# Projection: the four pairs of scores of a step in two groups instead of three

## The edit

In each step the scores of pairs 0 and 1 are both made between q and k, none between k and v, and pairs 2 and 3 in the middle of v's six matmuls, between its two halves of the depth. The matmuls, their number and the waits of each score are the same.

```diff
-            def product(s, kind):
+            def product(s, kind, ks):
                 i = 3 * s.j + kind
-                wait(pe, full_ready, s.proj(kind) - 2)
-                n = 0
-                for k in range(KD):
-                    for a, c in ((0, 0), (0, 1), (1, 0)):
+                if ks[0] == 0:
+                    wait(pe, full_ready, s.proj(kind) - 2)
+                for k in ks:
+                    for n, (a, c) in enumerate(((0, 0), (0, 1), (1, 0))):
...
-                        ins = nc.tensor.matmul(ps_p[i % 2][:], lhs, rhs, start=n == 0, stop=n == 3 * KD - 1)
-                        n += 1
-                ins.then_inc(proj_done, 1)
+                        ins = nc.tensor.matmul(ps_p[i % 2][:], lhs, rhs, start=k == 0 and n == 0, stop=k == KD - 1 and n == 2)
+                if ks[-1] == KD - 1:
+                    ins.then_inc(proj_done, 1)
...
-                product(s, 0)
+                product(s, 0, (0, 1))
                 if begun:
-                    score(s.before(), 0)
+                    for t in (0, 1):
+                        score(s.before(), t)
                 if s.j == 0:
                     pe.wait_ge(ct_ready, s.b + 1)
-                product(s, 1)
-                if begun:
-                    score(s.before(), 1)
+                product(s, 1, (0, 1))
                 if s.j == 1 and not s.first:
                     turn_maxima(s.b - 1, 1 - s.i)
-                product(s, 2)
+                product(s, 2, (0,))
                 if begun:
                     for t in (2, 3):
                         score(s.before(), t)
+                product(s, 2, (1,))
```

## The computation

```python
q = (queries @ Wq.T + bq).reshape(b, nq, H, D_K).transpose(0, 2, 1, 3)   # queries = layernorm(x)
k = (keys @ Wk.T + bk).reshape(b, nk, H, D_K).transpose(0, 2, 1, 3)      # keys = values = context
v = (values @ Wv.T + bv).reshape(b, nk, H, D_V).transpose(0, 2, 1, 3)
a = jnp.einsum('bhqd,bhkd->bhqk', q, k) / jnp.sqrt(jnp.float32(D_K))
mn = jax.nn.softmax(jnp.log(jnp.clip(g, 1e-06, None)) + a, axis=-1)
```

## The kernel as it stood

| what | value |
|---|---|
| median of 3 runs | 2472.3 us (2470.97 to 2474.34) |
| the profiled execution, its own time | 2465.41 us |
| its span | 2463.8 us, 49155 instructions |
| mean granted clock | 0.954 of full speed |
| TensorE matmuls busy | 2168.2 us, 88% |
| VectorE busy | 1928.1 us, 78% |
| ScalarE busy | 1306.3 us, 53% |
| GpSimd busy | 966.2 us, 39% |

### One profiled run, no edit

How to read it: one execution, slowest core, us unless ns; L and a number is a source line. 1 busy time by engine, 2 the same in 40 slices (tenths; PEclk the granted TensorE clock), 3 DMA queues, 4 the chain that set the end, 5 groups by cost and what they waited for, 6 DMA issues and landing times. The chain is left out here.

```text
span 2463.8 us, 49155 instructions
## 1 busy us (share of the span) xinstructions
PE 2168.2 (88%) x16782; PEld 1615.0 (66%) x16782; DVE 1928.1 (78%) x2720; ACT 1306.3 (53%) x1503; POOL 966.2 (39%) x959
## 2 busy tenths in 40 slices
PE   2599999966999999999999999998499299999997
PEld 2356555545666666666666666666277299999997
DVE  6478777755988888788888878898265379999997
ACT  3233333317766666566675656673055266666663
POOL 2122222212333333233333223341136367777777
PEclk8799999988999999999999999999699699999998
DMA  5333333345666666556666656663301577878773
GB/s 147 92 146 129 137 144 138 129 140 143 165 157 163 148 162 158 142 149 153 150 165 156 157 130 156 161 157 86 104 32 69 161 222 219 221 220 221 214 221 94
DMA packets 372102, 373.18 MB, mean 151 GB/s; under 512 B 75771, under 2 KB 335611, under 8 KB 371899
## 3 DMA queue, kind: packets, MB, share of 16 engines
q1 hardware_dynamic: 345080, 350.49, 50.3%
q0 software_dynamic: 22624, 20.26, 4.6%
q10 hardware_dynamic: 4224, 0.07, 0.1%
HBM read 221.23 MB, written 83.40 MB: 124 GB/s over the span
## 5 line engine op out<-in xcount | busy, mean ns | idle before, releaser
L934 ACT ACTIVATE att_prob<-att_ps_s 128x1024 f32<-128x1024 f32 x256 | 256.3, 1024 | 358.4 <-DVE att_prob L1045 283.2
L1023 DVE SCALAR_TENSOR_TENSOR att_prob<-att_ps_g,att_prob 128x512 f32<-128x512 f32 x512 | 328.5, 682 | 99.3 <-PE att_ps_g L1158 96.5
L470 DVE TENSOR_REDUCE prj_top<-prj_ps_s 128x2 f32<-128x1024 f32 x256 | 301.0, 1217 | 96.5 <-PE prj_ps_s L582 96.5
L863 POOL TENSOR_TENSOR att_dist<-att_cm,centre 128x256 f32<-128x256 f32 x128 | 88.7, 713 | 633.2 <-DVE att_turn L1010 395.2
L1172 PE MATMUL att_ps_v<-att_prob,att_v 128*64 128x256 f32 x2048 | 284.5, 400 | 4.1 <-DVE att_acc L1032 4.1
L1158 PEld LDWEIGHTS att_ps_g<-att_wide,att_raw 64*128 64x128 f32 x4096 | 272.4, 190 | 14.3
L1158 PE MATMUL att_ps_g<-att_wide,att_raw 64*128 64x128 f32 x4096 | 273.5, 274 | 0.0
L1138 PE MATMUL att_ps_s<-att_q,att_k 64*128 64x256 f32 x2048 | 266.9, 380 | 0.0
L1045 DVE TENSOR_TENSOR att_prob<-att_prob 128x1024 f32<-128x1024 f32 x192 | 244.3, 1273 | 0.0
L1822 ACT ACTIVATE ex_hid<-ex_ps_h,ex_b 128x256 f32<-128x256 f32 x312 | 148.4, 476 | 170.9 <-PE ex_ps_h L1890 155.0
L1138 PEld LDWEIGHTS att_ps_s<-att_q,att_k 64*128 64x128 f32 x2048 | 197.9, 190 | 25.0
(11 more groups left out here) (270 smaller groups left out, 4948.9 us busy)
## 6 DMA issues: line engine op xcount, KB each, us to landing
ex_w<-in_w SPq DMA_DIRECT2D x78, 1024.0 KB, 5.7
att_raw<-att_feat SPq DMA_DIRECT2D x512, 128.0 KB, 3.3
att_k<-k_rows SPq DMA_DIRECT2D x64, 512.0 KB, 6.5
att_v<-v_rows SPq DMA_DIRECT2D x64, 512.0 KB, 5.4
q_rows<-prj_q_full SPq DMA_DIRECT2D x32, 512.0 KB, 2.7
k_rows<-prj_k_full SPq DMA_DIRECT2D x32, 512.0 KB, 3.5
v_rows<-prj_v_full SPq DMA_DIRECT2D x32, 512.0 KB, 4.4
att_q<-q_rows SPq DMA_DIRECT2D x16, 1024.0 KB
```

Of the source, the lines that this page charges most:

```text
L470: nc.vector.tensor_reduce(top[s.i][:, t, 2 * s.j:2 * s.j + 2], ps_s[t % 2][:], op=ALU.max, axis=AX).then_inc(max_done, 1)
L934: nc.scalar.activation(out, ps_s[q % 2][:].rearrange("p e (a s) -> p e a s", a=2), ACT.Exp).then_inc(exp_done, 1)
L1023: nc.vector.scalar_tensor_tensor(out=p, in0=ps_g[:, e, :].rearrange("p (h n) -> p h n", h=H), scalar=GEO_MIN, in1=p, op0=ALU.max, op1=ALU. ...
```

## Forecast, written ahead of the run

TensorE was taken to bound the projection: a step of 6.32 - 0.40 = 5.92 us saves 25 us over 63 steps, less 7 us of stalls in eight batches, so 18 us gained: 2454 us, between 2447 and 2464.

## Measured

Faster: a run takes 1.0% less time than it did.

| what | before | after |
|---|---|---|
| median of 4 runs | 2472.97 us (2470.97 to 2474.34) | 2447.49 us (2444.05 to 2449.71) |
| ratio | | 0.9896, 95% interval 0.9879 to 0.9914 |
| the profiled execution, its own time | 2465.41 us | 2448.66 us |
| its span | 2463.8 us | 2447.1 us |

The change gains 25.5 us, 1.0%. The two profiled spans differ by 16.7 us only, because the profiled execution of before was quick behind the projection: from the projection's end to the experts' first instruction (532.5 to 1947.1 us of the span) it took 1414.6 us, the one after (507.4 to 1929.7 us) 1422.3 us, and the profiled executions of the four experiments 1422.0 to 1423.1 us. The medians are therefore compared, and the traces stage by stage.

What follows compares the result with a forecast made beforehand.

Steps and rivals of the forecast that it cites:

- A group costs about 0.40 us beyond its work: TensorE in the projection: each switch to scores costs 0.40 us extra, three times a step; two groups make 5.92 us.
- TensorE sets the pace and VectorE has 0.6 us of slack in each half: Projection step: VectorE needs 2.35 us for two maxima, TensorE's half is 2.96 us, leaving 0.6 us of slack.
- the detours: VectorE's moments (step 3), normalization (step 4) and low rows (step 6), behind the second group's maxima; part of 7 us given back.
- q's eviction: TensorE's wait for it in the projection, 0.93 us a batch before, was to shrink to 0.65 us.
- the moments: VectorE detour in step 3, 1.76 us long, making pair 3 wait for its buffer; stall estimated at 0.35 us.
- the normalization: VectorE detour in step 4, just behind the second group's maxima; stall estimated at 0.6 us.
- the low rows: VectorE detour in step 6, just behind the second group's maxima; stall estimated at 0.4 us.
- the three stalls on VectorE: TensorE's stalls from moments, normalization and low rows in steps 3, 4 and 6, estimated at 0.35, 0.6 and 0.4 us.
- The strongest way to the other side: Projection: two pairs need both score buffers, every group waits for VectorE; step 6.4 us, 2477 us; slower given 0.05.
- The handover: Between VectorE's maxima and TensorE's groups: estimated 0.85 us, which with maxima of 2.35 us makes 3.2 us.

## Looking back

### Why the prediction came out right in direction and a little short in size

**The main cause.** The kernel became 25.5 us faster because TensorE changes between full-row product matmuls and half-row score matmuls two times there and back in a step instead of three, and each time there and back costs it 0.40 us. The step went from 6.32 to 5.91 us, 0.41 us over 63 steps is 25.8 us, and the projection ended 25.1 us earlier in the trace. That it is the change of rows, and not the waits, is shown by a pair of runs in which the scores were multiplied over all 128 rows: two groups and three groups then had the same step, 6.05 and 6.07 us, with 0.23 us from every matmul to the next. That it goes by the number of groups is shown by a run with each of the four pairs alone: 6.69 us a step, 2486.3 us.

The Trainium skill, in TensorEngine Tiling (Array Packing), section Key Properties, says that changing the tiling mode, not just the tile, drains TensorE. The traces here agree: around a group of two pairs with half rows the weight load stands idle for 0.36 to 0.37 us, once before the group and once behind it, and with full rows, in a usual step, it does not. Within a group, where only the half of the rows changes, a pair still takes 0.23 us.

**A group costs about 0.40 us beyond its work.** This was read from the distances between starts, 1.60 us for six matmuls and 0.43 and 0.66 us for groups of one and two pairs. Right: the measured change of a step is 0.41 us. The prediction put it down to the switch without having shown it; the runs with the scores over full rows did. It put 0.20 us of it on the way into the group; the starts show 0.10 there (0.33 us instead of 0.23) and 0.10 behind the first product matmul after the group, with the same sum.

**TensorE sets the pace and VectorE has 0.6 us of slack in each half.** Right as idle time: VectorE idles 0.59 to 0.60 us before each two maxima, and TensorE's halves are 2.96 us. But this is not the delay that TensorE can bear. Two maxima end 0.54 + 2.36 = 2.90 us behind their group's start, and the second one's buffer is wanted 2.96 + 0.23 = 3.19 us behind it; a waiting score starts about 0.05 us after the maxima (279.25 after 279.20 in the rows below). That leaves about 0.24 us.

**The step that failed: VectorE's and ScalarE's side work, the detours, costs TensorE about 1 us a batch more than before, 7 us in all.** What a batch adds to its usual steps grew by 0.09 us, from 2.68 to 2.77. Both sides of this difference were off. After the change the stalls were estimated at 2.0 us a batch (0.65 for q's eviction, then 0.35, 0.6 and 0.4); the timeline shows 0.60, 0.19, 0.40 and 0.21. Before the change only one row of the list of TensorE's waits was counted, 0.93 us for q's eviction. The row beside it in the same list (115 to 500 us) was left out, and the timeline of starts shows more than either:

```profile
PE prj_ps_s L582 <- DVE prj_top L470: 2.0, 7, 0.3
```

```profile
287.27 0.51 PE L582 MATMUL prj_ps_s<-prj_k_hi,prj_q_hi 64*128 64x512 f32 x2
...
287.75 0.30 ACT L495 ACTIVATE prj_sd<-prj_mv,prj_eps 128x4 f32<-128x4 f32 x1 [3.13 <-DVE prj_mv L453]
287.96 0.69 ACT L521 ACTIVATE prj_q_full<-prj_ps_p,prj_bq 128x512 f32<-128x512 f32 x1
...
288.70 0.50 PE L573 MATMUL prj_ps_p<-prj_wv_hi,prj_ct_hi 128*128 128x512 f32 x1 [0.93 <-ACT prj_q_full L521]
...
296.62 0.50 PE L582 MATMUL prj_ps_s<-prj_k_hi,prj_q_hi 64*128 64x512 f32 x2
297.40 0.51 PE L582 MATMUL prj_ps_s<-prj_k_hi,prj_q_hi 64*128 64x512 f32 x2 [0.28 <-DVE prj_top L470]
```

These rows are of the kernel before, in its fourth batch. v starts 1.43 us behind pair 1 instead of 0.43, a stall of 1.00 us. It comes from the moments, by way of ScalarE: its square root (L495) waits for VectorE and stands ahead of q's eviction (L521) in ScalarE's order. Pair 3 starts 0.78 us behind pair 2 instead of 0.23, a stall of 0.55 us of which the row names 0.28. That is 1.55 us a batch already lost before. The same two places after the change, with the half in which the moments and the normalization fall:

```profile
276.88 2.32 DVE L470 TENSOR_REDUCE prj_top<-prj_ps_s 128x2 f32<-128x1024 f32 x2
...
277.12 0.40 PE L573 MATMUL prj_ps_p<-prj_ct_hi,prj_wk_lo 128*128 128x512 f32 x1
277.95 0.50 PE L573 MATMUL prj_ps_p<-prj_wv_hi,prj_ct_hi 128*128 128x512 f32 x1 [0.43 <-ACT prj_q_full L521]
...
278.83 0.92 PE L582 MATMUL prj_ps_s<-prj_k_hi,prj_q_hi 64*128 64x512 f32 x4
279.25 0.18 PEld L582 LDWEIGHTS prj_ps_s<-prj_k_hi,prj_q_hi 64*128 64x128 f32 x2 [0.23 <-DVE prj_top L470]
...
279.68 0.50 PE L573 MATMUL prj_ps_p<-prj_wv_hi,prj_ct_hi 128*128 128x512 f32 x1
...
284.93 1.13 PE L582 MATMUL prj_ps_s<-prj_k_hi,prj_q_hi 64*128 64x512 f32 x4
285.99 0.50 PE L573 MATMUL prj_ps_p<-prj_wv_hi,prj_ct_hi 128*128 128x512 f32 x1
```

v starts 0.83 us behind the last matmul of k instead of 0.23, and the two groups take 0.85 and 1.06 us instead of 0.66. With the low rows' 0.21 us the four stalls come to 1.40 us, 0.15 less than before. The rest of what a batch adds, 1.13 us before and 1.37 after, lies mostly in steps 1 and 5, where the transposes are. What the moments and the normalization now cost in the middle of v, they cost before at v's start and behind v. The guess for q's eviction after the change was close (0.65 us against 0.60). Off were the three stalls on VectorE, put at 1.35 us together where they are 0.80, and the stalls before, put at 0.93 where they are 1.55. With 7 us less taken off, the sum would have been 2472 - 25 = 2447 us, which is what was measured (2447.49); 2454 was the likeliest value named, and 2447 the range's lower end.

**The strongest way to the other side: every group waits for VectorE, step 6.4 us, 2477 us.** Not for this change, but right for a neighbour of it. The handover was put at 0.85 us, without a row for it. It is about 0.6: 0.54 us from the group's start to the first maximum (484.33 to 484.87 in the changed kernel) and 0.05 from the last maximum to the waiting score, so the two maxima take 2.95 us with it and not 3.2, and fit into a half of 2.96. With the second group behind v instead of in its middle, pair 1 waited about once a step (61 waits on VectorE), the step was 6.37 us and the time 2475.2 us, level with before. The even spacing, 2.96 us in each half against 2.36 us of maxima, is what keeps the gain.

### What to carry to other kernels

Where TensorE sets the pace, count how often it changes between full-row and partial-row matmuls, and read the price from the distances between starts around one such group; putting such work together pays by the number of changes saved. Then ask when the buffers of the joined work come free: the same two groups gained 25.5 us where they were spaced evenly and nothing where they were not. For stalls go by distances between starts, in the kernel before too, and not by the idle time beside the row, and expect detours of another engine to be hidden by a slow TensorE and to show as it gets faster: with the order of the kernel before and scores over full rows, the step fell from 6.32 to 6.07 us and what a batch adds to its usual steps rose from 2.68 to 3.49 us.

### What the runs showed of the hardware

The change between full and half rows costs 0.40 us there and back at a granted clock of 1.00, the higher of TensorE's two levels, where one matmul of 512 columns streams in 0.23 us: 0.10 us more into the group, 0.20 us in and out of the scores, and 0.10 us more behind the first product matmul. So running two heads side by side on half the rows, which saves 0.23 us a pair, should by these numbers lose 0.17 us in a group of one pair (0.23 us saved, 0.40 paid) and gain 0.06 us in a group of two, an estimate. The steps bear it out: with three groups half rows took 6.32 us and full rows 6.07, with two groups 5.91 and 6.05. With three groups, full rows took 2465.9 us against 2474.6 us for half rows on the same chip: they compute something else here, but the time shows that the side-by-side form, taken for itself, was a loss in the order before.
